# First layer's attention in a fused transformer kernel: heads in pairs, three banks for the first scores, constant rows by DMA

## The chip, the cores and the metric

The kernel runs on one core of a Trainium2 chip. The metric is the device time of one execution in microseconds, from first to last instruction. The engines are named as in the profile: PE (TensorE), DVE (VectorE), ACT (ScalarE), POOL (GpSimd), and SP (SyncE), which here only issues DMAs.

## The reference, cut to what matters

Two layers, each with an attention and a feed-forward part, on x of shape (4, 512, 256). Only the first attention's inner part is touched by the change:

```python
# B=4, S=512, H=16 heads of D=16; q from x, k and v from ctx_1024
scores = jnp.einsum('bshd,blhd->bhsl', q, k) / np.sqrt(D)
kvm = style_attention_mask[:, None, None, :]
scores = jnp.where(kvm > 0, scores, NEG)      # NEG = -1e9
attn = jax.nn.softmax(scores, axis=-1)
out = jnp.einsum('bhsl,blhd->bshd', attn, v)
```

All of it is float32. Behind it come the output projection, a mixture of 8 experts (top 2 of them), a second attention in a window of 128, and a quantised feed-forward part.

## The kernel before

The program is a row of blocks with a barrier between them. `project_l0` computes q, k and v and stores them in DRAM scratch, q and k each as a high part (rounded to the fast matmul format) and a low part (the rest). `attend_l0` is the block of this change. `finish_l0` divides by the softmax's sums and projects.

`attend_l0` works in 16 groups (4 batches of 4 groups), each of 4 heads. For one group:

- SP loads `qs` and `ks` (128 rows: high and low parts of q and k in four combinations of 16 rows each, a row for the mask in two parts, two rows for the maximum; the free axes are 4 heads and 512 positions) and `vs` (L397, L403, L404). Four buffers rotate.
- **First scores**: 16 matmuls (`s1`, L466), one for each head and query tile of 128. Each gives 128 queries by 512 keys in a PSUM bank, and DVE reduces it to minus the row's maximum (`maxima`, L552). Two banks rotate, so a matmul waits for the reduction two before it.
- **The maximum's way back**: when all 16 are reduced, DVE splits them in two parts and transposes them (`split_max`, L557 to L560), and SP writes them as two more rows of `qs` with 8 small DMAs (`put_max`, L413). Only then can the second scores of this group start (`max_in`, L472).
- **Second scores**: for each key tile of 128 (a *step*, four in a group) 4 matmuls (`s2`, L474) with keys on the partitions and the maximum subtracted by the extra rows; ACT takes the exponential in two instructions of two heads (L516); 4 matmuls with `vs` (`PV`, L501; a column of ones gives the sums) add to the output bank. After four steps ACT copies the bank to `attnT` (L531).

PE's order is written out by hand. While group i goes through its four steps, PE does the first scores of group i + 2 between them (`AHEAD = 2` groups), four in each step. Group i + 1's maxima are therefore complete before group i's first step. SP, between groups, does `put_max(i + 1)` and then loads group i + 3. POOL sets the constant rows of the first buffers at the start (L441 to L448), and issues, in step with PE, eight loads of expert weights (1 MB each, L453) and eight stores of zeros (L455) that later blocks need; the block ends when the last store of zeros has landed.

## Time and profile before

| | us |
|---|---|
| median of 3 runs | 1812.61 |
| lowest and highest | 1810.73, 1817.11 |
| span of the profiled execution | 1813.9 |
| `attend_l0`, from its first DMA issue to the first of the next block | 94.6 to 411.1 |

The profile is of one execution, whose span (1813.9 us from the first to the last instruction) is its own time to within what the runs differ. Durations below are from it. Busy time of an engine says how long it had an instruction at work, not that it set the pace; the pace is read from what each engine waited for. The granted clock is the share of TensorE's full clock (2.4 GHz) that it got in a stretch: 1.00 or 0.50 (1.2 GHz), or a mean of the two.

### The profile page before, as it was taken

Reading aid. Unit: us, or ns where it says so; the run is one execution under the profiler, and the core shown is the slowest. Engines: PE = TensorE matmul, PEld = TensorE weight load, DVE = VectorE, ACT = ScalarE, POOL = GpSimd, SP = SyncE. Lnnn points to the kernel's source line nnn. Section 1 sums busy time; section 2 is a strip of 40 time slices with the busy share of each in tenths; the row PEclk is TensorE's granted clock in tenths of the full one; section 3 lists DMA queues with packets and bytes.
Section 4 is the critical chain, followed back from the end, with each engine's and each line's share of the span. In section 5 each row is a group of like instructions: output and inputs, shape, how many; then the busy total and the mean of one; then the engine's idle time right before and its main releaser. Section 6 shows DMA issues by size and latency. Waiting matters only on the chain. (4 is left out here: it accounts for less than half of the span.)

```text
span 1813.9 us, 22116 instructions
## 1 busy us (share of the span) xinstructions
PE 1308.6 (72%) x6866; PEld 901.7 (50%) x6867; DVE 871.9 (48%) x1582; ACT 607.8 (34%) x1100; POOL 345.5 (19%) x283
## 2 busy tenths in 40 slices
PE   3728888875508999999207888889889788495018
PEld 1413333324505676676105667667667666374017
DVE  5246666623502222222474663664564565624971
ACT  0304554550102322322114453443453454134340
POOL 0030000000060000000471340332232133000800
PEclk8958999997658999999658999999999999798559
DMA  4764868825821001000520110110110110000001
GB/s 146 260 94 61 157 111 142 140 71 115 279 91 54 32 32 35 32 32 29 188 67 24 48 36 25 35 47 1 47 36 25 35 36 24 0 0 0 0 0 47
DMA packets 76663, 119.37 MB, mean 66 GB/s; under 512 B 11960, under 2 KB 49208, under 8 KB 75320
## 3 DMA queue, kind: packets, MB, share of 16 engines
q1 hardware_dynamic: 68328, 91.47, 21.6%
q0 software_dynamic: 8272, 27.01, 4.6%
q8 instruction: 46, 0.75, 0.2%
q14 instruction: 17, 0.14, 0.0%
HBM read 71.98 MB, written 29.29 MB: 56 GB/s over the span
## 5 line engine op out<-in xcount | busy, mean ns | idle before, releaser
L1157 POOL TENSOR_TENSOR pr<-pr,inv 128x512 f32<-128x512 f32 (+1 forms) x128 | 159.2, 1253 | 391.2 <-DVE inv L1351 391.2
L552 DVE TENSOR_REDUCE nmax<-psum 128x1 f32<-128x512 f32 x256 | 164.8, 687 | 101.0 <-PE psum L466 100.5
L1288 ACT ACTIVATE pr<-psum,nmax 128x256 f32<-128x256 f32 (+1 forms) x256 | 132.9, 526 | 222.3 <-DVE nmax L1346 222.3
L516 ACT ACTIVATE probs<-psum 128x1024 f32<-128x1024 f32 x128 | 129.5, 1025 | 176.7 <-PE psum L474 176.7
L466 PE MATMUL psum<-ks,qs 126*128 126x512 f32 x256 | 117.2, 513 | 46.9 <-DMA vs<-v_scr 35.2
L1202 PE MATMUL psum<-k_hilo,q_hilo 128*128 128x256 f32 (+1 forms) x256 | 105.0, 410 | 63.3 <-DVE k_hilo L1338 56.8
L875 PE MATMUL psum<-w_all,xT 128*128 x312 | 143.2, 602 | 1.0 <-DVE xT L928 0.7
L892 PE MATMUL psum<-w_all,hidT 128*128 x624 | 141.2, 379 | 0.4 <-ACT hidT L917 0.4
L1346 DVE TENSOR_REDUCE nmax<-psum 128x2 f32<-128x512 f32 (+1 forms) x128 | 105.4, 823 | 67.9 <-PE psum L1205 66.3
L1371 DVE COPY prT<-psum 128x512 f32<-128x512 f32 (+1 forms) x128 | 103.8, 811 | 49.8 <-PE psum L1216 49.8
L892 PEld LDWEIGHTS psum<-w_all,hidT 128*128 128x128 f32 x624 | 115.6, 190 | 15.2 <-issue 1.2
L466 PEld LDWEIGHTS psum<-ks,qs 126*128 126x128 f32 x256 | 47.8, 203 | 144.6 <-DVE nmax L552 101.3
L917 ACT ACTIVATE hidT<-psum 128x512 f32<-128x512 f32 x78 | 42.4, 595 | 222.5 <-PE psum L882 222.5
L1517 PE MATMUL psum<-wdT,gate 128*128 128x256 f32 x192 | 43.6, 391 | 101.6 <-ACT gate L1539 101.6
L935 DVE TENSOR_TENSOR hid<-psum,b_all 128x512 f32<-128x512 f32 x78 | 54.0, 692 | 124.5 <-PE psum L875 124.5
L474 PE MATMUL psum<-qs,ks 128*128 128x512 f32 x256 | 85.9, 422 | 21.5 <-DMA vs<-v_scr 18.4
L1216 PE MATMUL psum<-ident,pr 128*128 128x128 f32 x640 | 95.4, 282 | 6.9 <-DVE prT L1371 6.9
L1227 PE MATMUL psum<-prT,v 128*64 128x128 f32 x1280 | 99.8, 286 | 0.2
L1202 PEld LDWEIGHTS psum<-k_hilo,q_hilo 128*128 128x128 f32 x256 | 50.8, 198 | 83.8 <-issue 73.7
L1517 PEld LDWEIGHTS psum<-wdT,gate 128*128 128x128 f32 x192 | 37.7, 197 | 107.4 <-ACT gate L1539 102.0
L1216 PEld LDWEIGHTS psum<-ident,pr 128*128 128x128 f32 x640 | 79.6, 147 | 15.4 <-issue 8.6
L875 PEld LDWEIGHTS psum<-w_all,xT 128*128 128x128 f32 x312 | 57.2, 194 | 59.2 <-issue 59.2
(262 smaller groups left out, 2410.0 us busy)
## 6 DMA issues: line engine op xcount, KB each, us to landing
q_lohi<-q_hilo SPq DMA_DIRECT2D x64, 256.0 KB, 3.6
qs<-q_scr SPq DMA_DIRECT2D x64, 128.0 KB
ks<-k_scr SPq DMA_DIRECT2D x64, 128.0 KB
w_all<-in_w POOLq DMA_DIRECT2D x8, 1024.0 KB, 6.4
w_all<-in_w SPq DMA_DIRECT2D x8, 1024.0 KB, 12.1
xs_scr<-zeros POOLq DMA_DIRECT2D x8, 624.0 KB, 7.4
xs<-xs_scr SPq DMA_DIRECT2D x39, 128.0 KB, 2.0
ys_scr<-y POOLq DMA_DIRECT2D x39, 128.0 KB, 2.0
```

Of the source, the lines that this page charges most:

```text
L466: nc.tensor.matmul(ps_s1[:, s % 2], qs[n][0:R_MAX, j, t * P:(t + 1) * P], ks[n][0:R_MAX, j, :], start=True, stop=True).then_inc(s1_psum, 1)
L516: nc.scalar.activation(probs[:, c % 2, 2 * half:2 * half + 2], ps_s2[:, 2 * half:2 * half + 2], ACT.Exp).then_inc(probs_ready, 1)
L552: v.tensor_reduce(nmax[:, n, s:s + 1], ps_s1[:, s % 2], AX.X, ALU.max, negate=True).then_inc(s1_max, 1)
L875: last = nc.tensor.matmul(ps_h[:, half], xT[:, k], w, start=k == 0, stop=k == KC - 1)
L892: last = nc.tensor.matmul(ps_y, hidT[:, m], w, start=m == 0, stop=m == MH - 1)
L1157: nc.gpsimd.tensor_tensor(pr[:, qt, :, 0:w], pr[:, qt, :, 0:w], inv[:, qt].unsqueeze(2).to_broadcast([P, 2, w]), ALU.mult).then_inc(s["p_r ...
L1202: mm(out, xa[:, n, a, qt * P:(qt + 1) * P], ya[:, n, a, k0 * P:k0 * P + w], start=True, stop=False)
L1216: last = nc.tensor.transpose(psum[:, 4 + a, c * P:(c + 1) * P], pr[:, qt, a, c * P:(c + 1) * P], ident[:])
L1227: last = mm(psum[DH1 * a:DH1 * (a + 1), 6, qt * P:(qt + 1) * P], vv[:, k0 + c, p * P + a * DH1:p * P + (a + 1) * DH1], prT[:, u % 2, a, c ...
L1288: last = nc.scalar.activation(pr[:, qt, a, 0:w], psum[:, 2 * (u % 2) + a, 0:w], ACT.Exp, bias=nmax[:, qt, a:a + 1], accum_out=sums[:, qt, ...
L1346: v.tensor_reduce(nmax[:, qt], psum[:, 2 * (u % 2):2 * (u % 2) + 2, 0:w], AX.X, ALU.max, negate=True).then_inc(s["max_ready"], 1)
L1371: v.tensor_copy(prT[:, u % 2, :, 0:w], psum[:, 4:6, 0:w]).then_inc(s["t_read"], 1)
```

## The change

`attend_l0` is rewritten; nothing else changes.

- A matmul's rows are halved. `qs` and `ks` hold two heads one above the other: rows 0 to 51 for one, rows 64 to 115 for the other. Three combinations (high by high, high by low, low by high) stand for the four of before. A first score uses 50 rows, a second score 52. Successive matmuls alternate between the halves.
- Three PSUM banks rotate for the first scores (two before), four hold second scores, one the output (two before).
- PE runs 24 first scores ahead of the steps (32 before), that is one and a half groups.
- DVE only reduces and transposes. The split in two parts goes to POOL. DVE transposes group i's maxima after the third reduction of group i + 1.
- The constant rows come by DMA from a small tile of ones, four DMAs for each of the four buffers. A group's load is 15 DMAs (10 before).
- SP loads all four buffers before the first `put_max`.
- All loops are unrolled. POOL issues the weights and zeros behind its own splits, the last two pairs right after group 15's split.

```diff
--- before.py
+++ after.py
@@ -340,246 +340,198 @@
 def attend_l0(nc, psum, q_scr, k_scr, kneg_scr, v_scr, attnT, w1_dram, w1_all, w1_in, xs_scr):
...
     NGRP = B * NG0
-    AHEAD, NBUF = 2, 4
-    R_MASK, R_MAX, R_ALL = 4 * DH0, P - 2, P
-    LOADS = 2 * 4 + 1 + 1
+    NBUF, NP = 4, G0 // 2
+    HALF = P // 2
+    R_MASK, R_MAX, R_END = 3 * DH0, 3 * DH0 + 2, 3 * DH0 + 4
+    NFILL = G0 * TPB
+    AHEAD = NFILL + NFILL // 2
+    S1_BANKS, S2_FIRST, O_BANK = 3, 3, 7
+    HALVES = range(2)
+    LOADS = 16 * (2 * 3 * 2 + 2 + 1)
+    CONSTS = 16 * 4
     MAX_IN = 16 * 2 * 4
...
-        qs = [sb(f"qs{n}", [R_ALL, G0, S], F32R) for n in range(NBUF)]
-        ks = [sb(f"ks{n}", [R_ALL, G0, S], F32R) for n in range(NBUF)]
+        qs = [sb(f"qs{n}", [P, NP, S], F32R) for n in range(NBUF)]
+        ks = [sb(f"ks{n}", [P, NP, S], F32R) for n in range(NBUF)]
         vs = [sb(f"vs{n}", [P, TPB, G0 * SLOT]) for n in range(NBUF)]
...
+        ones = sb("ones_rows", [2, NP, S])
+        nmax = sb("nmax", [P, NBUF, NFILL])
+        mparts = sb("mparts", [P, 2, 2 * NFILL], F32R)
+        mpartsT = sb("mpartsT", [P, NBUF, 2 * NFILL])
         probs = sb("probs", [P, 2, G0, S])
...
-        ps_s1, ps_s2, ps_o = psum[:, 0:2], psum[:, 2:6], psum[:, 6:8]
...
+        def rows(tile, h, first, last):
+            return tile[HALF * h + first:HALF * h + last]
         @block.sync
         def _(sp):
...
+            def constants(n):
+                for h in HALVES:
+                    sp.dma_start(rows(qs[n], h, R_MASK, R_MAX).bitcast(F32), ones[:]).then_inc(loaded[n], 16)
+                    sp.dma_start(rows(ks[n], h, R_MAX, R_END).bitcast(F32), ones[:]).then_inc(loaded[n], 16)
+            def load(i):
+                n, (b, g) = i % NBUF, divmod(i, NG0)
+                if i >= NBUF:
+                    sp.wait_ge(pv_done, (i - NBUF + 1) * TPB)
+                for tile, scr, order in ((qs[n], q_scr, (0, 0, 1)), (ks[n], k_scr, (0, 1, 0))):
                     for r, part in enumerate(order):
...
+                        for h in HALVES:
+                            src = scr[part, b].rearrange("(g p h d) n -> g h d p n", p=NP, h=2, d=DH0)[g, h]
+                            sp.dma_start(rows(tile, h, r * DH0, (r + 1) * DH0).bitcast(F32), src).then_inc(loaded[n], 16)
+                for h in HALVES:
+                    neg = kneg_scr[b, g].unsqueeze(1).to_broadcast([2, NP, S])
+                    sp.dma_start(rows(ks[n], h, R_MASK, R_MAX).bitcast(F32), neg).then_inc(loaded[n], 16)
+                sp.dma_start(vs[n][:], v_scr[b, g].rearrange("t p n -> p t n")).then_inc(loaded[n], 16)
+            def put_max(i):
+                n = i % NBUF
                 sp.wait_ge(maxT_ready, i + 1)
...
+                for h in HALVES:
+                    dst = rows(qs[n], h, R_MAX, R_END).bitcast(F32).rearrange("r j (t c q) -> r c (j t) q", c=4, q=32)
                     for c in range(4):
...
-            for i in range(AHEAD + 1):
-                load_rows(i, i)
-            for i in range(AHEAD + 1):
-                sp.wait_ge(rows_set[i], 2)
-                sp.wait_ge(pool_set, i + 1)
-                load_mask_v(i, i)
...
-                        sp.wait_ge(pv_done, i * TPB + FREE)
...
+                        first = 32 * c + 16 * h
+                        sp.dma_start(dst[:, c], mpartsT[first:first + 16, n, :]).then_inc(max_in[n], 16)
+            load(0)
+            sp.wait_ge(ones_ready, 1)
+            constants(0)
+            for i in range(1, NBUF):
+                constants(i)
+                load(i)
+            for i in range(NGRP):
+                put_max(i)
+                if i and i + NBUF - 1 < NGRP:
+                    load(i + NBUF - 1)
         @block.gpsimd
         def _(pool):
...
-                pool.wait_ge(pv_done, e * (NGRP // E0 * TPB) + 2 * TPB + FREE)
...
+            def weights_and_zeros(e):
+                pool.dma_start(w1_all[:, e], w1_dram[e].rearrange("(k p) h -> p k h", p=P)).then_inc(w1_in, 16)
+                pool.dma_start(xs_parts[:, e], zeros[:]).then_inc(zeroed, 16)
+            for i in range(NGRP):
+                pool.wait_ge(s1_max, (i + 1) * NFILL)
+                if i >= 2:
+                    pool.wait_ge(maxT_ready, i - 1)
+                parts = mparts[:, i % 2].rearrange("p (h r m) -> p h r m", h=2, r=2)
+                m = nmax[:, i % NBUF].rearrange("p (h m) -> p h m", h=2)
+                nc.gpsimd.tensor_copy(parts[:, :, 0], m).then_inc(hi_ready, 1)
+                pool.wait_ge(hi_ready, i + 1)
+                nc.gpsimd.tensor_tensor(parts[:, :, 1], m, parts[:, :, 0].bitcast(F32), ALU.subtract).then_inc(parts_ready, 1)
+                if i >= 4 and i % 2 == 0 and i // 2 - 2 < E0:
+                    weights_and_zeros(i // 2 - 2)
+            for e in range(NGRP // 2 - 2, E0):
+                weights_and_zeros(e)
             pool.wait_ge(zeroed, 16 * E0)
         @block.tensor
         def _(pe):
...
+            def fill(f):
+                i, s = divmod(f, NFILL)
+                pt, h = divmod(s, 2)
+                p, t = divmod(pt, TPB)
+                n = i % NBUF
+                if s == 0:
+                    pe.wait_ge(loaded[n], CONSTS + (i // NBUF + 1) * LOADS)
+                if f >= S1_BANKS:
+                    pe.wait_ge(s1_max, f - S1_BANKS + 1)
+                nc.tensor.matmul(psum[:, f % S1_BANKS], rows(qs[n], h, 0, R_MAX)[:, p, t * P:(t + 1) * P], rows(ks[n], h, 0, R_MAX)[:, p, :],
+                                 start=True, stop=True).then_inc(s1_psum, 1)
+            def s2(i, c, p):
+                n = i % NBUF
+                if c == p == 0:
+                    pe.wait_ge(max_in[n], (i // NBUF + 1) * MAX_IN)
+                for h in HALVES:
+                    last = nc.tensor.matmul(psum[:, S2_FIRST + 2 * p + h], rows(ks[n], h, 0, R_END)[:, p, c * P:(c + 1) * P],
+                                            rows(qs[n], h, 0, R_END)[:, p, :], start=True, stop=True)
+                last.then_inc(s2_psum, 1)
+            def pv(i, c):
+                n = i % NBUF
+                if c == 0 and i:
+                    pe.wait_ge(o_read, i)
+                for j in range(G0):
+                    last = nc.tensor.matmul(psum[SLOT * j:SLOT * (j + 1), O_BANK], vs[n][:, c, SLOT * j:SLOT * (j + 1)],
+                                            probs[:, c % 2, j, :], start=c == 0, stop=c == TPB - 1)
+                last.then_inc(pv_done, 1)
+            for f in range(AHEAD):
+                fill(f)
+            for p in range(NP):
+                s2(0, 0, p)
+            done = AHEAD
+            for i in range(NGRP):
+                for c in range(TPB):
+                    step = i * TPB + c
+                    i2, c2 = divmod(step + 1, TPB)
+                    for p in range(NP):
+                        pe.wait_ge(probs_ready, step * NP + p + 1)
+                        if i2 < NGRP:
+                            s2(i2, c2, p)
+                        if p == NP - 1:
+                            pv(i, c)
+                        for f in range(done, min(done + 2, NGRP * NFILL)):
+                            fill(f)
+                        done += 2
         @block.scalar
         def _(act):
...
+            def exps(i, c, p):
+                step = i * TPB + c
+                act.wait_ge(s2_psum, step * NP + p + 1)
+                if p == 0 and step >= 2:
+                    act.wait_ge(pv_done, step - 1)
+                nc.scalar.activation(probs[:, c % 2, 2 * p:2 * p + 2], psum[:, S2_FIRST + 2 * p:S2_FIRST + 2 * p + 2], ACT.Exp).then_inc(probs_ready, 1)
+            def keep(i):
+                act.wait_ge(pv_done, (i + 1) * TPB)
+                nc.scalar.activation(attnT[:, i], psum[:, O_BANK], ACT.Copy).then_inc(o_read, 1)
+            for i in range(NGRP):
+                for c in range(TPB):
+                    exps(i, c, 0)
+                    if c == 0 and i:
+                        keep(i - 1)
+                    exps(i, c, 1)
+            keep(NGRP - 1)
         @block.vector
         def _(dve):
             v = nc.vector
...
-                chain.step(v.tensor_copy(mhi[:], nmax[:, n]))
...
-                chain.step(v.tensor_tensor(mparts[:, 16:32], nmax[:, n], mhi[:].bitcast(F32), ALU.subtract))
-                v.transpose(mpartsT[:, n], mparts[:]).then_inc(maxT_ready, 1)
...
+            v.memset(ones[:], 1.0).then_inc(ones_ready, 1)
+            def turn_max(i):
+                dve.wait_ge(parts_ready, i + 1)
+                v.transpose(mpartsT[:, i % NBUF], mparts[:, i % 2].bitcast(F32)).then_inc(maxT_ready, 1)
+            for f in range(NGRP * NFILL):
+                i, s = divmod(f, NFILL)
+                pt, h = divmod(s, 2)
+                at = h * (NFILL // 2) + pt
+                dve.wait_ge(s1_psum, f + 1)
+                v.tensor_reduce(nmax[:, i % NBUF, at:at + 1], psum[:, f % S1_BANKS], AX.X, ALU.max, negate=True).then_inc(s1_max, 1)
+                if i and s == 2:
+                    turn_max(i - 1)
+            turn_max(NGRP - 1)
...
```

What the change does to the order, in three places. First PE, at the end of group 0's steps. `qs1`, `ks1` belong to group 1 and `qs2`, `ks2` to group 2, whose first scores are L466 before and L455 after; the second scores are L474 and L464. Before, from the second scores of group 0's last key tile to the first ones of group 1:

```order
L474 MATMUL psum<-qs0,ks0 128x512 [waits probs_ready]
L474 MATMUL psum<-qs0,ks0 128x512
L501 MATMUL psum<-probs,vs0 32x512 x4
L465 REGISTER_ALU
L466 MATMUL psum<-ks2,qs2 128x512 [waits s1_max]
L465 REGISTER_ALU
L466 MATMUL psum<-ks2,qs2 128x512 [waits s1_max]
L494 ISA
L472 ISA [waits probs_ready]
L474 MATMUL psum<-qs1,ks1 128x512 [waits max_in1]
```

And after, from the last first scores of group 1 on:

```order
L455 MATMUL psum<-ks1,qs1 128x512 [waits s1_max] x2
L464 MATMUL psum<-qs0,ks0 128x512 [waits probs_ready]
L464 MATMUL psum<-qs0,ks0 128x512
L455 MATMUL psum<-ks2,qs2 128x512 [waits s1_max,grp_loaded2]
L455 MATMUL psum<-ks2,qs2 128x512 [waits s1_max]
L464 MATMUL psum<-qs0,ks0 128x512 [waits probs_ready]
L464 MATMUL psum<-qs0,ks0 128x512
L473 MATMUL psum<-probs,vs0 32x512 x4
L455 MATMUL psum<-ks2,qs2 128x512 [waits s1_max] x2
L464 MATMUL psum<-qs1,ks1 128x512 [waits max_in1,probs_ready]
```

Before, all of group 1's first scores stood ahead of group 0's steps; now the last two of them stand one step (four first scores of group 2) ahead of the matmul that waits for their maxima.

Second DVE, from its first reduction on. Before:

```order
L552 TENSOR_REDUCE nmax<-psum 128x1 [waits s1_psum] x16
L557 CAST mhi<-nmax 128x16 [waits s1_max]
L558 COPY mparts<-mhi 128x16 [waits a0_link]
L559 TENSOR_TENSOR mparts<-nmax,mhi 128x16
L560 STREAM_TRANSPOSE mpartsT<-mparts 128x32 [waits a0_link]
```

After:

```order
L520 MEMSET ones_rows 2x1024
L531 TENSOR_REDUCE nmax<-psum 128x1 [waits s1_psum] x19
L524 STREAM_TRANSPOSE mpartsT<-mparts 128x32 [waits mparts_ready]
L531 TENSOR_REDUCE nmax<-psum 128x1 [waits s1_psum] x16
```

The transpose stood behind reduction 16 and stands now behind reduction 19, and the three small operations ahead of it are POOL's.

Third SP, at the start of the block. Before:

```order
L397 DMA qs0<-q_scr 16x4x512 x4
L397 DMA ks0<-k_scr 16x4x512 x4
...
L403 DMA ks2<-kneg_scr 2x4x512 [waits pool_set,rows_set2]
L404 DMA vs2<-v_scr 128x4x128
L413 DMA qs0<-mpartsT 1x16x32 [waits maxT_ready,pool_set,rows_set3]
L413 DMA qs0<-mpartsT 1x16x32 x7
```

After:

```order
L392 DMA qs0<-q_scr 16x2x512 x6
L392 DMA ks0<-k_scr 16x2x512 x6
L395 DMA ks0<-kneg_scr 2x2x512 x2
L396 DMA vs0<-v_scr 128x4x128
L381 DMA qs0<-ones_rows 2x1024 [waits ones_ready]
...
L396 DMA vs3<-v_scr 128x4x128
L405 DMA qs0<-mpartsT 2x8x32 [waits maxT_ready]
L405 DMA qs0<-mpartsT 2x8x32 x7
```

The first `put_max` stood behind 30 DMAs (three groups, the first one's `vs` behind 25 others) and stands now behind 76 (four groups of 15 and 16 of ones, the first group's 15 at the head).

## Rows read from the trace of the kernel before

**Rows 1.** Costliest groups: line, engine, operation | busy, mean ns | idle before, releaser.
```profile
L552 DVE TENSOR_REDUCE nmax<-psum 128x1 f32<-128x512 f32 x256 | 164.8, 687 | 101.0 <-PE psum L466 100.5
...
L466 PE MATMUL psum<-ks,qs 126*128 126x512 f32 x256 | 117.2, 513 | 46.9 <-DMA vs<-v_scr 35.2 <-DVE nmax L552 3.5
```

**Rows 2.** Groups' stretches: us, busy (count) of PE, PEld, DVE, ACT, POOL; clock, DMA, GB/s.
```profile
264.10:279.30 15.20, 12.99 (x61) 5.05 (x59) 11.02 (x21) 7.66 (x8) 1.26 (x2) 1.00 0.66 89
...
sum 231.86, PE 205.23 PEld 86.83 DVE 152.79 ACT 120.92 POOL 9.18; mean PE 14.66 PEld 6.20 DVE 10.91 ACT 8.64 POOL 0.66
```

**Rows 3.** Timeline of one step: start, duration, instruction [idle before, releaser].
```profile
254.76 2.58 DVE L552 TENSOR_REDUCE nmax<-psum 128x1 f32<-128x512 f32 x4 [1.19 <-PE psum L466]
254.79 0.62 PE L474 MATMUL psum<-qs,ks 128*128 128x512 f32 x2
...
257.00 1.06 PE L501 MATMUL psum<-probs,vs 128*32 128x512 f32 x8
...
258.53 0.69 DVE L552 TENSOR_REDUCE nmax<-psum 128x1 f32<-128x512 f32 x1 [1.19 <-PE psum L466]
```

**Rows 4.** Waits in the block: line, releaser, us in total, times, longest.
```profile
PE psum L474 <- DMA vs<-v_scr: 18.4, 9, 2.9
```

**Rows 5.** Costliest groups, POOL alone: the smallest two-dimensional operation.
```profile
L1149 POOL TENSOR_SCALAR_AFFINE_SELECT band_f<-band_f 128x128 f32<-128x128 f32 x1 | 0.3, 293 | 0.0
```

**Rows 6.** Timeline around the last group, from its maxima to its end.
```profile
381.24 0.21 DVE L560 STREAM_TRANSPOSE mpartsT<-mparts 128x32 f32<-128x32 f32 x1
...
381.48 5.14 SPq L413 DMA_DIRECT2D qs<-mpartsT  x8
...
388.86 1.35 PE L474 MATMUL psum<-qs,ks 128*128 128x512 f32 x4 [2.73 <-DMA qs<-mpartsT]
...
400.88 0.60 ACT L531 ACTIVATE attnT<-psum 128x512 f32<-128x512 f32 x1 [1.27 <-PE psum L501]
```

**Rows 7.** Stretches behind the wait that ends at 388.86, as Rows 2.
```profile
389.70:393.00 3.30, 3.30 (x12) 1.03 (x11) 0.00 (x0) 1.83 (x2) 0.00 (x0) 0.50 0.00 0
393.20:396.20 3.00, 3.00 (x19) 0.96 (x21) 0.00 (x0) 2.94 (x4) 0.00 (x0) 1.00 0.00 0
```

**Rows 8.** Timeline of PE: a step begun behind a wait, and the next.
```profile
246.41 1.21 PE L474 MATMUL psum<-qs,ks 128*128 128x512 f32 x2 [2.15 <-DMA vs<-v_scr]
...
251.03 0.62 PE L474 MATMUL psum<-qs,ks 128*128 128x512 f32 x2
```

**Rows 9.** Timeline of SP and PE at the start of the block.
```profile
94.60 1.73 SPq L397 DMA_DIRECT2D qs<-q_scr  x4
...
104.14 1.83 SPq L397 DMA_DIRECT2D ks<-k_scr  x4
...
120.42 1.22 PE L466 MATMUL psum<-ks,qs 126*128 126x512 f32 x2 [35.15 <-DMA vs<-v_scr]
...
145.79 1.80 PE L474 MATMUL psum<-qs,ks 128*128 128x512 f32 x4
```

**Rows 10.** Two stretches at the start of the block, as Rows 2.
```profile
90.00:120.00 30.00, 0.00 (x0) 0.00 (x0) 7.21 (x8) 0.00 (x0) 15.54 (x9) 0.50 0.94 138
120.00:145.00 25.00, 21.04 (x31) 8.85 (x31) 19.84 (x34) 0.00 (x0) 0.00 (x0) 0.50 0.08 16
```

**Rows 11.** Timeline at the end of the block, and at the end of the next.
```profile
402.27 0.57 POOL L455 DMA_DIRECT2D xs_scr<-zeros  x1
...
411.06 0.56 SPq L604 DMA_DIRECT2D sums<-attnT  x1
...
459.62 0.48 DVE L643 SCALAR_TENSOR_TENSOR x_tok<-psum,xmask,x_tok 128x256 f32<-128x256 f32 x1 [1.24 <-PE psum L623]
460.59 0.40 SPq L693 DMA_DIRECT2D wr<-in_router  x1
```

**Rows 12.** The maximum's DMAs: issue in ns (min/median/max), landing in us.
```profile
L413 SPq DMA_DIRECT2D qs<-mpartsT x128: 503/589/1417, 134.4 to 386.0; - x128
...
DMA to landing us min/median/max: 1.6/1.8/6.0
```

More of the change, by code:

```diff
@@ L408, in put_max @@
+            def put_max(i):
+                n = i % NBUF
                 sp.wait_ge(maxT_ready, i + 1)
-                for part in range(2):
-                    dst = qs[n][R_MAX + part:R_MAX + part + 1].bitcast(F32).rearrange("r j (t c q) -> r c (j t) q", c=4, q=32)
+                for h in HALVES:
+                    dst = rows(qs[n], h, R_MAX, R_END).bitcast(F32).rearrange("r j (t c q) -> r c (j t) q", c=4, q=32)
                     for c in range(4):
-                        sp.dma_start(dst[:, c], mpartsT[32 * c + 16 * part:32 * c + 16 * part + 16, n, :]).then_inc(max_in[n], 16)
@@ L415, in _ @@
-            for i in range(AHEAD + 1):
-                load_rows(i, i)
-            for i in range(AHEAD + 1):
-                sp.wait_ge(rows_set[i], 2)
-                sp.wait_ge(pool_set, i + 1)
-                load_mask_v(i, i)
-            sp.wait_ge(rows_set[NBUF - 1], 2)
-            sp.wait_ge(pool_set, NBUF)
-            put_max(0, 0)
-            def body(i0, more):
-                for n in range(NBUF):
-                    i = i0 + n
-                    if more or n < NBUF - 1:
-                        put_max(i + 1, (n + 1) % NBUF)
-                    if more or n + AHEAD + 1 < NBUF:
-                        sp.wait_ge(pv_done, i * TPB + FREE)
-                        load(i + AHEAD + 1, (n + AHEAD + 1) % NBUF)
@@ L436, in _ @@
-            turns(sp, body)
+                        first = 32 * c + 16 * h
[10 more added lines that the diff above has]
+                    load(i + NBUF - 1)
@@ L507, in _ @@
-            turns(pe, body)
+            def fill(f):
[9 more added lines that the diff above has]
+                                 start=True, stop=True).then_inc(s1_psum, 1)
@@ L509, in _ @@
         @block.scalar
         def _(act):
-            def exps(step, c):
-                for half in range(2):
-                    act.wait_ge(s2_psum, step * 2 + half + 1)
-                    if half == 0:
-                        act.wait_ge(pv_done, step - 1 + FREE)
-                    nc.scalar.activation(probs[:, c % 2, 2 * half:2 * half + 2], ps_s2[:, 2 * half:2 * half + 2],
-                                         ACT.Exp).then_inc(probs_ready, 1)
-            exps(0, 0)
-            exps(1, 1)
@@ L522, in body @@
-            def body(i0, more):
-                for n in range(NBUF):
-                    i = i0 + n
-                    exps(i * TPB + 2, 2)
-                    exps(i * TPB + 3, 3)
-                    if more or n < NBUF - 1:
-                        exps(i * TPB + 4, 0)
-                        exps(i * TPB + 5, 1)
-                    act.wait_ge(pv_done, (i + 1) * TPB + FREE)
-                    nc.scalar.activation(attnT[:, bass.ds(i, 1)].rearrange("p a n -> p (a n)"), ps_o[:, n % 2], ACT.Copy).then_inc(o_read, 1)
@@ L533, in _ @@
-            turns(act, body)
+            def exps(i, c, p):
[7 more added lines that the diff above has]
+                nc.scalar.activation(attnT[:, i], psum[:, O_BANK], ACT.Copy).then_inc(o_read, 1)
@@ L563, in _ @@
-            maxima(0, 0, 0, 16)
-            split_max(0, 0)
-            chain.close()
-            for i in range(1, AHEAD):
-                maxima(i, i, 0, 16)
-            def body(i0, more):
-                for n in range(NBUF):
-                    i = i0 + n
-                    ahead = more or n + AHEAD < NBUF
-                    if more or n < NBUF - 1:
-                        split_max(i + 1, (n + 1) % NBUF)
-                    if ahead:
-                        maxima(i + AHEAD, (n + AHEAD) % NBUF, 0, 16)
@@ L578, in _ @@
-            with dve.Fori(0, NGRP // NBUF - 1) as t:
-                chain.loop(t, NBUF * 3)
-                body(t * NBUF, True)
-                chain.end(NGRP // NBUF - 1)
-            body(NGRP - NBUF, False)
+            v.memset(ones[:], 1.0).then_inc(ones_ready, 1)
[10 more added lines that the diff above has]
+                    turn_max(i - 1)
```

104 lines of the change are left out of this document (4 added, 100 removed).

## Prediction

> **What bounds the kernel now.** I read first the costliest groups. DVE's reductions of the first scores (L552) are the largest group of all, and DVE stood idle 101 us ahead of them, nearly all for PE's first scores (L466) [rows 1]. So neither engine is full in this block. The stretches by group show 14 periods that sum to 231.86 us, 16.56 us each, with PE busy 14.66, DVE 10.91 and ACT 8.64 [rows 2]. In one step of the timeline DVE does four reductions in 2.58 us, waits 1.19 us, and the next round starts 3.77 us after the last (254.76 to 258.53); meanwhile PE does second scores, PV (1.06 us) and, between them, first scores that wait for one of two banks [rows 3]. That is a ring: PE in order, two banks, DVE. Four steps of 3.77 us are 15.1 us, which the period from 264.10 shows [rows 2]. The rest of the mean, 1.5 us a group, goes with waits of PE for a group's load: nine, 18.4 us in all [rows 4]. The maximum is hardly waited for (once, 2.73 us [rows 6]): it has almost a whole group to come back.
>
> **The pace without the new wait.** A third bank and shorter ways for PE break the ring. DVE then needs 4 x 0.645 = 2.58 us a step [rows 3], and that is the floor; 3.77 us is the ceiling, if the halves don't run side by side and PV still makes DVE idle. I take 2.9, near the floor, since with three banks one score lies ready while PV runs for 1.06 us. The trace shows no pair of matmuls in different halves of the rows, so their overlap has no row: two second scores take 0.62 us one behind the other [rows 3], side by side a little over half of it. This would be 8 x 0.2 = 1.6 us of PE for a group's second scores, and as much for its first ones, none on DVE's path.
> The Trainium skill, "TensorEngine Tiling (Array Packing)", under "Performance Considerations" (PSUM Bottleneck), warns that tiling speeds TensorE and leaves the reading of PSUM as the limit. If the matmuls set the pace, the pairs would take 3.2 us off every group; by this rule and by the reductions' row they give DVE's pace and no more.
>
> **The maximum's way back is now short of time.** In PE's new order the last first scores of group i + 1 stand one step ahead of group i + 1's second scores, with four first scores of group i + 2 between. But the maximum's way takes: POOL's two small operations (0.29 us is the nearest row, 128 x 128 elements [rows 5]; twice that and the hand-overs, under 1 us), hidden, because DVE transposes only after the third reduction of the next group, whose matmul stands behind PV in the step; then the transpose; then eight DMAs on SP; then their landing. In the last group before, where nothing covers it, this is seen whole: the transpose ends at 381.45, SP issues from 381.48 to 386.62 (0.64 us each), and PE starts the second scores at 388.86 [rows 6]. 7.4 us from transpose to PE. Issues of 503 to 1417 ns (median 589) and landings of 1.6 to 6.0 us (median 1.8) say that this is the normal price and that more is possible [rows 12].
> PE is in order, so for that time no second scores, no exponentials, no PV; DVE reduces three more banks and stops.
>
> **Period of a group**, from the start of its second scores to those of the next. Three steps finish the next group's first scores. The first of them runs in part at half clock: behind the wait that ends at 388.86, PE has a granted clock of 0.50 until 393 and 1.00 after [rows 7], and in the middle of the block a step begun behind a wait of 2.15 us took 4.62 us (246.41 to 251.03 [rows 8]) where 3.77 is normal, 0.85 more. With DVE's slack gone I charge 1.3: 4.2 + 2.9 + 2.9 = 10.0 us. In the fourth step the third first score comes behind PV, at 2.4, its matmul and reduction take 0.4 + 0.69, the transpose 0.21 [rows 6]: 3.7 us. Then 7.4. Sum 21.1 us against 16.56.
> The wait seen by PE is about 8 us of it, fifteen times (groups 1 to 15). The Trainium skill, "TensorE: Matmul & The Clock Gate", section on HAM oscillation, describes this: a loop that waits for DMA between short bursts begins each burst slow. By it the 1.3 us come fifteen times; were it at one wait alone, the sum would be 18 us less.
>
> **The start** gains. Before, group 0's `vs` is the DMA that PE waits for, until 120.42, behind three groups of rows; second scores begin at 145.79 [rows 9]. Now group 0 comes first: 19 DMAs of about 0.45 us (20 in 9.54 us from 94.60 to 104.14 [rows 9]) end at 103, and PE starts near 105. Its 24 first scores end by 122. But the first `put_max` stands behind 76 DMAs: 94.6 + 76 x 0.45 = 128.8. The bytes would allow it (4.3 MB at 138 GB/s [rows 10], 31 us, 126). With 5.1 us of issues and 2.1 us of landing the second scores begin at 136.0, 9.8 us earlier. The memsets of POOL and DVE (15.5 and 7.2 us [rows 10]) that go were hidden behind the loads; they are worth nothing more.
>
> **The end** gains too. Before, ACT's last copy ends at 401.48 [rows 6], POOL issues the last zeros at 402.27, and the next block begins at 411.06, when they have landed; a block with nothing under way hands over in 0.5 us (460.10 to 460.59) [rows 11]. Now the last pairs go out some 20 us ahead. 9.1 us saved.
>
> **At nothing:** the load of 15 DMAs instead of 10. SP needs 15 x 0.45 + 5.1 = 11.9 us a group; the wait of PE hides it in 21.1, and the load, issued at the group's start, has over a group to land. If the wait were not there, SP at 11.9 would be the next bound, over DVE's 16 x 0.645 + 0.21 = 10.5. One output bank instead of two puts ACT's copy (0.6 us [rows 6]) ahead of an exponential, where ACT has room. Weights and zeros move in the same stretches as before.
>
> **Sum.** Second scores of group 0 at 136.0; fourteen periods of 21.1 are 295.4; the last is 1.9 shorter (the transpose of group 15 needs no third reduction): 19.2. Group 15 starts at 450.6. Its own end, from 388.86 to 401.48 before [rows 6], is the same work: 12.6. Then 0.5. The next block starts at 463.7 instead of 411.06: 52.6 us later. What follows is unchanged. On the profiled execution's 1813.9 us this gives 1866.5; the median of the runs is 1.3 us lower: 1865. Each microsecond of the period is worth 15.
>
> **Rivals.**
> *The clock stays at half.* Between 120 and 145 PE was busy 21 of 25 us and yet at 0.50 all the time [rows 10]; a stretch with 8 us of waiting in 21 may be like it. Against: four steps without first scores got it back [rows 7]. A step then costs about 4.5 (the 4.62 of rows 8 was mostly such): 3 x 4.5 + 5.0 + 7.4 = 25.9, 72 us more, 1937. Halves that don't overlap lead the same way. 20%.
> *Short waits, full clock.* Steps at the floor with no surcharge: 3 x 2.6 + 3.4 + 7.4 = 18.6, 38 us less, 1828. The first row of what follows the wait speaks against it [rows 7]. 17%.
> *Faster: the eight DMAs are cheap.* They now write two rows of 8 pieces instead of one of 16, with fixed addresses. If SP issued them as it does `ks` and `vs` loads, 0.38 each (0.48 with gaps, rows 9), the way back falls to about 5.3; with steps at the floor and full clock the period is 16.5, and the kernel 69 us less, 1796. It turns where the period is below 17.6. Against: the issues of the last group, with fixed addresses too, cost 0.64 [rows 6]. 8%.
> *The wait isn't there at all* (DVE or SP bound at 10.5 to 11.9 us a group: 1706 to 1727). PE's order excludes it unless the way back takes under 3 us. 2%.
>
> **Numbers.** The forecast with its neighbours (1840 to 1890) 50%, half clock 20%, full clock 17%, faster 10% with the two last; 3% within 0.3% (5 us, about what three runs of this kernel tell from no change). Slower 87%. The range, 1822 to 1925, leaves out the faster cases and the slow half of the half-clock case.
>
> **What would show it.** In the new profile: PE's second scores (L464) waiting for `qs<-mpartsT` some fifteen times, 6 to 9 us each; ACT and DVE idle with it; clock 0.50 after each; 2.6 to 3.3 us a step otherwise; SP's maximum issues 5 us a group; second scores first at about 136; no gap of 9 us at the end. If PE waits for banks or loads instead, or if the period is under 17.6 us, I am wrong.

## The result, and the profile after

The changed kernel takes 1872.08 us (median of 4 runs, 1867.61 to 1877.35), the one before 1812.21 us beside it. The ratio is 1.033, with an interval of 1.030 to 1.035: slower by 60 us. The profiled execution has a span of 1866.0 us and a mean granted clock of 0.845, where the one before had 1813.9 us and 0.872.

The costliest groups of the page, and the waits in total, of the changed kernel (columns as in [rows 1] and [rows 4]):

```profile
L531 DVE TENSOR_REDUCE nmax<-psum 128x1 f32<-128x512 f32 x256 | 160.8, 682 | 181.5 <-PE psum L455 181.5
...
L464 PE MATMUL psum<-qs,ks 52*128 52x512 f32 x256 | 77.2, 524 | 138.4 <-DMA qs<-mpartsT 136.8
...
L455 PE MATMUL psum<-ks,qs 50*128 50x512 f32 x256 | 95.6, 555 | 33.0 <-DMA ks<-ones_rows 20.2
...
PE psum L464 <- DMA qs<-mpartsT: 136.8, 16, 17.3
```

DVE's reductions (L531, before L552 [rows 1]) take what they took. Their idle time rose from 101 to 181.5 us, put down to PE's first scores. But PE was not late because it was full: its second scores waited 136.8 us, in 16 groups of 16, for the maximum's DMAs (17.3 us of it at the block's start). A group in the middle of the block shows the order of events (timeline; the fence leaves out the rows between):

```profile
260.43 0.80 PE L464 MATMUL psum<-qs,ks 52*128 52x512 f32 x2 [7.85 <-DMA qs<-mpartsT]
...
262.01 1.94 PE L473 MATMUL psum<-probs,vs 128*32 128x512 f32 x8
...
264.35 0.40 PE L464 MATMUL psum<-qs,ks 52*128 52x512 f32 x2
...
267.00 0.50 PE L455 MATMUL psum<-ks,qs 50*128 50x512 f32 x2
...
267.34 0.40 PE L464 MATMUL psum<-qs,ks 52*128 52x512 f32 x2
...
267.54 2.48 DVE L531 TENSOR_REDUCE nmax<-psum 128x1 f32<-128x512 f32 x4 [0.51 <-PE psum L455]
...
270.49 2.48 DVE L531 TENSOR_REDUCE nmax<-psum 128x1 f32<-128x512 f32 x4 [0.46 <-PE psum L455]
...
274.04 0.20 DVE L524 STREAM_TRANSPOSE mpartsT<-mparts 128x32 f32<-128x32 f32 x1
...
274.27 5.21 SPq L405 DMA_DIRECT2D qs<-mpartsT  x8
...
280.66 0.80 PE L464 MATMUL psum<-qs,ks 52*128 52x512 f32 x2 [7.26 <-DMA qs<-mpartsT]
```

Read it as five pieces: 3.92 us for the first step (260.43 to 264.35, in part at half clock), 2.99 (to 267.34), 2.95 (to 270.29), 3.95 to the end of the transpose at 274.24, and 6.42 from there to PE. Sum 20.23 us. The steps are DVE's: 2.48 us of reductions, 0.46 to 0.51 idle. SP needs 5.21 us to issue eight DMAs, and that alone is most of the way back.

The stretches (as in [rows 2]) show the clock: the part behind the wait, the next, and the group's whole period.

```profile
257.50:264.00 6.50, 3.57 (x16) 1.22 (x16) 1.29 (x2) 1.02 (x1) 0.00 (x0) 0.50 0.20 76
264.30:271.00 6.70, 5.99 (x37) 2.15 (x35) 5.48 (x9) 5.38 (x7) 0.00 (x0) 1.00 0.40 111
...
260.40:280.70 20.30, 12.06 (x66) 4.38 (x66) 10.12 (x17) 8.47 (x9) 0.41 (x2) 0.84 0.19 54
```

PV takes 1.94 us in the first stretch and 1.06 in the second. The block's two ends, in the timeline:

```profile
105.74 1.22 PE L455 MATMUL psum<-ks,qs 50*128 50x512 f32 x3 [20.20 <-DMA ks<-ones_rows]
...
131.74 5.25 SPq L405 DMA_DIRECT2D qs<-mpartsT  x8
...
138.07 1.22 PE L464 MATMUL psum<-qs,ks 52*128 52x512 f32 x4 [17.26 <-DMA qs<-mpartsT]
...
439.46 0.74 POOL L425 DMA_DIRECT2D w_all<-in_w  x1
...
439.77 5.23 SPq L405 DMA_DIRECT2D qs<-mpartsT  x8
...
441.44 0.57 POOL L426 DMA_DIRECT2D xs_scr<-zeros  x1
...
452.16 1.22 PE L464 MATMUL psum<-qs,ks 52*128 52x512 f32 x4 [13.09 <-DMA qs<-mpartsT]
...
466.11 0.60 ACT L507 ACTIVATE attnT<-psum 128x512 f32<-128x512 f32 x1 [1.27 <-PE psum L473]
466.98 0.59 SPq L556 DMA_DIRECT2D sums<-attnT  x1
```

The middle waits were 7.2 to 7.6 us, and 7.8 to 8.2 in the six groups that had a pair of weights and zeros issued just ahead of their maximum; the last was 13.09. Behind that one the last group took 14.55 us (452.16 to 466.71), at a mean clock of 0.66. The next block begins at 466.98, 55.9 us later than before [rows 11]; what follows was 3.8 us shorter in this execution, which gives the spans' difference of 52.1. The medians differ by 60 because the profiled execution of the changed kernel was the shortest of its four.

### The profile page after: what moved, and what is told of

Its sections match the earlier page's. It is cut to its first block and busy times, and to the rows that moved or that the text cites. A ratio compares the mean times of both kernels' runs of the same rounds, so it can differ in the third digit from the quotient of the medians.

```text
span 1866.0 us, 21292 instructions
## 1 busy us (share of the span) xinstructions
PE 1267.8 (68%) x6866; PEld 871.2 (47%) x6867; DVE 851.8 (46%) x1527; ACT 606.4 (32%) x1100; POOL 338.2 (18%) x307
## 5 line engine op out<-in xcount | busy, mean ns | idle before, releaser
L531 DVE TENSOR_REDUCE nmax<-psum 128x1 f32<-128x512 f32 x256 | 160.8, 682 | 181.5 <-PE psum L455 181.5
L464 PE MATMUL psum<-qs,ks 52*128 52x512 f32 x256 | 77.2, 524 | 138.4 <-DMA qs<-mpartsT 136.8
L455 PE MATMUL psum<-ks,qs 50*128 50x512 f32 x256 | 95.6, 555 | 33.0 <-DMA ks<-ones_rows 20.2
L464 PEld LDWEIGHTS psum<-qs,ks 52*128 52x128 f32 x256 | 34.3, 237 | 151.9 <-issue 126.1
L455 PEld LDWEIGHTS psum<-ks,qs 50*128 50x128 f32 x256 | 41.2, 227 | 125.1 <-DVE nmax L531 98.6
```

The costliest lines, as they stand in the source:

```text
L455: nc.tensor.matmul(psum[:, f % S1_BANKS], rows(qs[n], h, 0, R_MAX)[:, p, t * P:(t + 1) * P], rows(ks[n], h, 0, R_MAX)[:, p, :], start=True ...
L464: last = nc.tensor.matmul(psum[:, S2_FIRST + 2 * p + h], rows(ks[n], h, 0, R_END)[:, p, c * P:(c + 1) * P], rows(qs[n], h, 0, R_END)[:, p, ...
L531: v.tensor_reduce(nmax[:, i % NBUF, at:at + 1], psum[:, f % S1_BANKS], AX.X, ALU.max, negate=True).then_inc(s1_max, 1)
```

## The experiments

Times are medians, ratios against the kernel before on the same chip. "Period" is the mean over groups 1 to 15 between their first PVs: 16.2 us before, 21.0 after.

### The order of PE: first scores two groups ahead

```
-    AHEAD = NFILL + NFILL // 2
+    AHEAD = 2 * NFILL
```

> PE runs 32 first scores ahead (two groups, as before the change) instead of 24; nothing else. Theory W (the maximum's way back is short of time): its transpose now comes a good three steps ahead of the second scores instead of at the wait itself, so the wait for the eight DMAs is covered. What is left is SP: it waits for the last PV of a group (1.7 us behind the group's start), issues a load (7.4 us) and then the maximum (5.3 us), which lands in 1.1 us: a period of about 15.6 us instead of 21.0, some 75 us less than the change, 1797 us; the first second scores stay at 138. Rival R (the change is slow by its halves of rows, the clock or the third bank, and the wait is only where it shows): little gained, above 1860 us.

Measured: 1805.26 us, 0.9968 (0.9955 to 0.9981). Period 17.2 us. So one number of the order is worth 67 us (1872 less 1805) and takes the whole loss back, to 0.3% under the kernel before. The cause of the loss is shown: the maximum had too little of PE's order before it. The period is still longer than before the change (17.2 against 16.2); the block's start, 8.0 us earlier than before, and its end, 8.3 us shorter, make up for that. Nor is the period the 15.6 that was expected, and PE still waits:

```profile
PE psum L464 <- DMA qs<-mpartsT: 67.1, 15, 12.3
...
SPq L392 <- PE psum L473: 57.1, 12, 5.6
...
SPq L405 <- DVE mpartsT L524: 23.8, 3, 9.2
```

The first row is PE's, the others SP's queue. SP is rarely held by the transpose (L405, 3 times), but 12 times by a load (L392) that waits for the PV that frees its buffer. SP is in order: the maximum of the next group stands behind that load. The wait has moved from the data to the queue. Turning the two round on SP is the next run:

```
+            put_max(0)
...
                 load(i)
-                put_max(i)
+                put_max(i + 1)
```

> 32 first scores ahead, and SP writes group i + 1's maximum before it loads group i + 3, as in the kernel before. The ring is then: load 7.4, landing 2, the next group's first three first scores and the transpose 3, maximum 5.3: 17.7 us a period, with PE waiting for loads and not for the maximum. So about the time of ahead32, within 15 us of it: the order of SP's work moves the wait from one to the other and does not remove it. If loads were not in a ring: a period of 12.7 us (SP's own work), 1740 us.

Measured: 1831.66 us, 1.010 (1.0075 to 1.0124), 26 us worse than `ahead32` where less than 15 was expected. The second scores' wait shrinks (27.7 us, 12.5 of it at the start), and PE waits for loads instead:

```profile
PE psum L457 <- DMA vs<-v_scr: 54.0, 13, 5.8
...
PE psum L466 <- DMA qs<-mpartsT: 27.7, 7, 12.5
```

In neither order did the one queue serve both in time.

### A shorter way back for the maximum

```
-                for h in HALVES:
+                for h in HALVES[:1]:
...
+            def put_max_half(i):        # on ACT, behind the group's last exponentials
+                act.wait_ge(maxT_ready, i + 1)
+                for c in range(4):
+                    act.dma_start(dst[:, c], mpartsT[first:first + 16, n, :]).then_inc(max_in[n], 16)
```

> Of the eight DMAs that write a group's maximum, SP issues four and ACT's queue the other four, behind the group's last exponential. Theory W: the way back is a sum of issues on one queue, eight at 0.65 us, so that half of them side by side takes 2.6 us off the 6.4 us between transpose and second scores, fifteen times: 39 us less than the change, 1833 us. Rival L (the landing or a shared DMA engine sets the way back, not the issues): within 10 us of the change.

Measured: 1865.81 us, 1.0306 (1.0283 to 1.033), only 6 us better than the change, with intervals that overlap, where 39 us were expected. By its number this is the rival L. The timeline shows two kinds of groups. Where no weights go beside the maximum, the way back did get shorter:

```profile
273.57 2.68 SPq L405 DMA_DIRECT2D qs<-mpartsT  x4
273.58 2.58 ACTq L515 DMA_DIRECT2D qs<-mpartsT  x4
...
277.69 0.79 PE L464 MATMUL psum<-qs,ks 52*128 52x512 f32 x2 [4.99 <-DMA qs<-mpartsT]
```

The transpose ends at 273.54: 4.15 us to PE instead of 6.42. Where a pair of weights and zeros was issued just ahead, it did not:

```profile
289.51 0.74 POOL L425 DMA_DIRECT2D w_all<-in_w  x1
...
291.49 2.66 SPq L405 DMA_DIRECT2D qs<-mpartsT  x4
291.50 2.58 ACTq L515 DMA_DIRECT2D qs<-mpartsT  x4
298.64 0.80 PE L464 MATMUL psum<-qs,ks 52*128 52x512 f32 x2 [8.02 <-DMA qs<-mpartsT]
```

The transpose ends at 291.46: 7.18 us to PE, and the changed kernel has 7.0 to 7.3 in such groups. In both kernels PE starts 9.0 to 9.3 us after the weights' issue in each of them, though the maximum's last issue ended 3.9 to 4.6 us ahead of PE here and 1.8 to 2.1 us ahead there. So in these groups the landing beside 1.6 MB sets the way back, as L has it. Eight groups gained 2.0 to 2.7 us each, 18 us together, and the others nothing; 6 us of the 18 arrived. PE's timeline and one stretch show where the rest is:

```profile
259.57 1.93 PE L473 MATMUL psum<-probs,vs 128*32 128x512 f32 x8
...
264.16 1.93 PE L473 MATMUL psum<-probs,vs 128*32 128x512 f32 x8
...
258.00:277.60 19.60, 14.38 (x64) 4.99 (x64) 10.12 (x17) 8.57 (x9) 0.41 (x2) 0.67 0.22 56
```

Two PVs take 1.93 us, and the step between them 4.59. A second slow step, 1.65 us more, stands behind the wait in eight of the fourteen middle groups, in the changed kernel in one; the mean clock of these groups is 0.75 instead of 0.78. Most of what the wait gave, the clock took. That is a reading of the rows; the next runs try to hold the clock by force.

```
                 if c == p == 0:
+                    if i >= 3:                      # clock_kept: if i, and 24 of them
+                        for _ in range(31):         # results that nothing reads
+                            nc.tensor.matmul(psum[:, S2_FIRST], ks row tile, qs row tile, start=True, stop=True)
                     pe.wait_ge(max_in[n], ...)
```

> Ahead of each wait for the maximum (from group 1 on) PE does 24 more second-score matmuls of the last group into a bank that is free then; their results are not used. At full clock they take 5.3 us and end inside the wait. Theory W with the surcharge of the half clock: no 0.50 behind the waits, the step after a wait takes 2.9 instead of 3.9 us, 1.0 to 1.5 us a period, 15 to 22 us less than the change, 1852 us. If the clock is down when they start (24 x 0.43 = 10 us) they make the wait longer and the run slower, first in group 1. Rival: the step after the wait is slow for another reason (cold start of the pipeline of engines): no gain.

Measured: 1874.74 us, 1.0357 (1.0299 to 1.0415): missed, no gain. In the middle of the block the 24 matmuls lasted 5.62 us from 257.26, PE then stood idle for 2.53 us, and the next PV took 1.94 us: half clock all the same. Two periods went the other way:

```profile
201.94:229.33 27.39, 27.29 (x90) 13.59 (x89) 9.64 (x17) 8.25 (x9) 1.97 (x4) 0.52 0.34 99
```

Here PE was busy 27.3 of 27.4 us and yet at half clock, so that the 24 matmuls outlasted the wait. The two periods cost 12 us against the change; eleven of the other thirteen were shorter than there, by 0.1 to 2.0 us. The cover was too short to say what a kept clock is worth. With 31:

> The changed kernel with 31 unused matmuls ahead of each wait from group 3 on (24 left PE idle for 2.5 us at the end of the wait, and the clock went to 0.50 there). 31 x 0.234 = 7.2 us at full clock, as long as the wait. If the half clock behind the wait is what idleness brings: the clock stays at 1.00 from group 3 on, the step behind the wait takes 2.9 to 3.0 us, 1.1 us a period and 14 us in all less than the change: 1858 us. If the clock falls all the same, the matmuls overrun the wait at 0.43 us each and the run takes over 1880 us.

Measured: 1857.4 us, 1.0289 (1.0258 to 1.0321), the time that was expected. Its timeline and stretches:

```profile
268.23 7.23 PE L464 MATMUL psum<-qs,ks 52*128 52x512 f32 x31
...
275.56 0.50 PE L468 MATMUL psum<-qs,ks 52*128 52x512 f32 x2
...
276.47 1.07 PE L477 MATMUL psum<-probs,vs 128*32 128x512 f32 x8
...
258.00:276.00 18.00, 16.97 (x93) 9.17 (x93) 9.88 (x17) 8.00 (x9) 0.41 (x2) 1.00 0.23 61
...
298.81:319.07 20.26, 18.85 (x98) 9.74 (x96) 9.95 (x18) 8.47 (x10) 0.41 (x2) 0.92 0.20 55
```

In the first stretch PE is busy 17 of 18 us, the clock stays at 1.00, and the first PV takes 1.07 us. But it held so in only six of the twelve middle periods that the matmuls cover; in the other six it was 0.91 or 0.92, as in the second stretch, with a slow step behind the wait in spite of them. Where it held, a period without weights is 18.6 us, against 20.3 in the changed kernel: the half clock costs 1.7 us a group, nearly all of it in the first step, which takes 2.2 us instead of 3.9 from its second scores to the next step's. The run's 14.7 us (11 us if each kernel is set against the one before that ran beside it) are for the most part this price in these six groups. Kept in all fifteen, the clock would give some 26 us of the 60, by an estimate from these periods; the rest is the wait itself. The expectation had 1.1 us a group in all thirteen, so that its total is right by luck.

This is the pattern that the Trainium skill describes in "TensorE: Matmul & The Clock Gate", section on HAM oscillation: a loop whose bursts end in a DMA wait starts each burst slow. Its rule agrees with the change's trace (the first PV behind each of the sixteen waits takes 1.9 us). Its advice, to arrange the loop so that PE stays at full clock, worked with 31 matmuls in six periods of twelve; that PE is busy was not enough by itself in the 27.39 us of `clock_kept` above.

### Do the halves run side by side?

```
-                pt, h = divmod(s, 2)
+                h, pt = divmod(s, NFILL // 2)
...
-                for h in HALVES:
+                for p in range(NP):
```

> Order of the heads changed so that successive first scores, and the two second scores of a pair, lie in the same half of the rows; the same matmuls otherwise. If halves run side by side only when they alternate, each pair costs 0.22 us more at full clock and 0.43 at half. Theory W: that is off DVE's path at full clock, but three pairs stand between the end of the wait and PV at half clock, so 1 to 2 us a period, 15 to 30 us more than the change. If the pairs do not overlap anyway: the same as the change.

Measured: 1924.27 us, 1.0632 (1.0599 to 1.0664), 52 us over the change, more than the 15 to 30 expected. The same work, only with neighbours in one half. Two second scores of one half take, at full clock:

```profile
275.12 0.62 PE L464 MATMUL psum<-qs,ks 52*128 52x512 f32 x2
```

as before the change [rows 3], and 0.40 us in alternating halves (267.34 above). So they do overlap. The rest of the excess goes with the clock (a reading of the rows): between 200 and 300 us it was 0.61, with the change 0.82. "TensorEngine Tiling (Array Packing)", "Key Properties", in the Trainium skill says that tiles can run their matmuls in parallel; 0.40 us for two against 0.62 is what this case shows of it.

### Was the last wait the weights' traffic?

```
-                if i >= 4 and i % 2 == 0 and i // 2 - 2 < E0:
-                    weights_and_zeros(i // 2 - 2)
+                if i >= 2 and i % 2 == 0:
+                    weights_and_zeros(i // 2 - 1)
```

(the last pair at group 13, none beside group 15's maximum)

> The changed kernel with the eight pairs of expert weights and zeros issued from group 2 on, so that none goes out with group 15's maximum (two pairs did, 3.2 MB). If these are why the last wait for the maximum took 13.1 us instead of some 7.3: 5 to 7 us less than the change, 1866 us. If not, the same as the change within 3 us.

Measured: 1870.24 us, 1.0315 (1.0289 to 1.0341). The last wait, group 15's, fell by more than was said:

```profile
456.67 1.22 PE L464 MATMUL psum<-qs,ks 52*128 52x512 f32 x4 [7.06 <-DMA qs<-mpartsT]
```

7.06 us instead of 13.09, so the two pairs beside it cost 6 us there, and the last period is 18.5 us instead of 24.6. But in total 1.8 us were gained, within the intervals of both, and in the profiled execution the block even ends 4.0 us later (470.98). The fourteen periods before the last one rose from 20.7 to 21.4 us on the mean, 10 us together. About 1.6 us of this is two more groups with a pair beside their maximum; the rest is five more steps at half clock. Whether the moved traffic brings these, or they fall otherwise from execution to execution, was not tested.

### A queue for the loads of `ks`

On top of `AHEAD = 2 * NFILL`, POOL's queue issues the eight `ks` and mask DMAs of a group, so that SP's is free for the maximum:

```
+            def load_k(i):
+                if i >= NBUF:
+                    pool.wait_ge(pv_done, (i - NBUF + 1) * TPB)
+                for r, part in enumerate((0, 1, 0)):
+                    for h in HALVES:
+                        pool.dma_start(rows(ks[n], h, r * DH0, (r + 1) * DH0).bitcast(F32), src).then_inc(loaded_k[n], 16)
```

> 32 first scores ahead, and the loads of ks with its mask rows go out on POOL's queue (8 DMAs a group, right behind POOL's split of the maxima), so that SP keeps 7 loads and the 8 DMAs of the maximum. Theory S (with 32 ahead the wait that is left is SP's chain: PV of the last group, load, maximum): SP's chain is now 1.7 + 3.5 + 5.3 + 1.1 = 11.6 us, as long as four steps of 2.94 (11.8): period 12 to 13 us, PE hardly waits for the maximum, 15 x 4.5 = 68 us less than ahead32: about 1740 us, well under the kernel before. Rival (the wait left in ahead32 is the landing, or DMA traffic): above 1790 us.

Measured: 1777.12 us, 0.9803 (0.9777 to 0.9829). Faster than both kernels, but not 1740. Against `ahead32` the block is 32 us shorter, and nearly half of this is its start: with the loads on two queues the first PV comes at 127.13 instead of 141.52. The period fell only from 17.2 to 16.0. In the middle of the block periods of 12.8 to 14.3 and of 18.3 to 18.9 us take turns. The timeline tells the two kinds apart:

```profile
201.46 5.42 SPq L404 DMA_DIRECT2D qs<-mpartsT  x8
...
203.52 0.75 POOL L438 DMA_DIRECT2D w_all<-in_w  x1
...
204.26 0.58 POOL L439 DMA_DIRECT2D xs_scr<-zeros  x1
...
211.80 0.80 PE L480 MATMUL psum<-qs,ks 52*128 52x512 f32 x2 [5.35 <-DMA qs<-mpartsT]
...
221.50 5.53 SPq L404 DMA_DIRECT2D qs<-mpartsT  x8
...
228.22 0.51 PE L480 MATMUL psum<-qs,ks 52*128 52x512 f32 x2 [1.70 <-DMA qs<-mpartsT]
```

From SP's last issue to PE it is 1.2 us in a group without weights (227.03 to 228.22) and 4.9 us with them (206.88 to 211.80): the few bytes of the maximum land behind 1.6 MB. In five groups like this one the way back is 10.3 to 10.5 us, in those without weights 6.4 to 6.8. So weights and zeros were sent one at a time, one in every group:

```
+                if i >= 1:
+                    item(i - 1)      # even: weights, odd: zeros
```

> As k_on_pool, but the expert weights and the zeros go out one at a time, weights behind one group's load and zeros behind the next one's, the last zeros behind the start of group 15; in k_on_pool a pair goes out every second group, and just the groups behind it waited 5 to 8 us for the maximum (periods of 12.8 and 18 in turn). Theory D (1.6 MB in the DMA engines together with a load hold up the landing of the maximum): half of it at a time, so waits of 2 us or less and the clock stays up: periods of 13 to 14 us, some 30 us less than k_on_pool: 1747 us. If the waits come from something else (SP's chain): the same as k_on_pool.

Measured: 1761.92 us (1758.77 to 1765.81), 0.9751 (0.973 to 0.9772); period 14.9. This is the best version: 47 us under the kernel before (1808.48 beside it), 110 under the change. It is 15 us better than `k_on_pool`, where 30 were expected: behind weights PE still waits 3.0 to 3.9 us and not 2, 35.5 us in all. The halved way back on top of it:

> As k_on_pool_spread, with four of the eight DMAs of the maximum issued from ACT's queue. It takes 2.6 us off the way back and puts 2.5 us of issues into ACT, which has 2.9 - 2.05 = 0.9 us a step to spare, 3.5 a group. If the way back still is late in most groups: 10 to 20 us less than k_on_pool_spread; if it is in time there: the same or up to 15 us more, for ACT's exponentials then come later.

Measured: 1782.5 us, 0.9844 (0.9811 to 0.9876), 20 us worse, outside both expectations; period 16.5. The timeline shows what was overlooked:

```profile
213.07 2.94 SPq L404 DMA_DIRECT2D qs<-mpartsT  x4
...
216.69 2.58 ACTq L534 DMA_DIRECT2D qs<-mpartsT  x4
```

ACT's queue is in order too. Its four DMAs stand behind the group's last exponentials and leave 3.6 us after SP's, so that the way back is 7.4 us in most groups (here from 213.04 to 220.46), where without the halving it was 8.1 to 9.0 behind weights and 6.4 to 6.8 behind zeros. PE's waits are 36.9 us in all, hardly more than 35.5. The rest goes with TensorE's clock, by a reading of the rows alone: it was 0.70 or less in eight of the fourteen periods between the first PVs of groups 1 and 15, in `k_on_pool_spread` in none (0.77 to 1.00).

The third bank alone, `S1_BANKS = 2` in `k_on_pool`:

> As k_on_pool, but two banks rotate for the first scores, as before the change; the third is not used. It prices the third bank where the maximum is not waited for. If the third bank is what took a step from 3.77 to 2.94 us: 64 x 0.6 to 0.8 = 38 to 53 us more than k_on_pool. If the shorter pairs of matmuls did it: under 10 us more.

Measured: 1818.63 us, 0.9987 (0.9951 to 1.0024), 41.5 us over `k_on_pool`. At full clock a step takes 3.53 us (PV at 244.87 and 248.40) against 2.94, so the third bank is worth 0.59 us a step. It is not worth 64 times that: in `k_on_pool` the last step of a group waits for the maximum in any case, and its periods at full clock are 12.8 us against 14.2 here, 1.4 us a group or 23 us in all. Four of this kernel's ten runs (1798.55 to 1802.17) lie just so far above `k_on_pool`. The six others (1818.57 to 1825.67) go with the clock: in the profiled one, the longest, it was 0.50 to 0.54 in eight of fifteen periods, and a step then takes 5.19 us, with three banks 4.59. The 41.5 us are therefore the bank and the clock together.

## Why the prediction was right, and where it was not

- **What bounded the kernel before.** The ring of two banks: `k_on_pool_2banks` shows it in the changed order, where the step is 3.53 us with two banks and 2.94 with three. The 0.24 us up to the 3.77 of before may be PE's shorter pairs; no run takes them by themselves.
- **A step.** Forecast 2.9, measured 2.94 to 2.99, DVE's reductions plus 0.5.
- **The wait.** Forecast about 8 us, fifteen times; measured 7.2 to 8.2 in the middle groups. `ahead32` shows that PE's order makes it.
- **The way back.** Forecast 7.4 us from transpose to PE, measured 6.4 where no weights go beside it. The term was taken from the last group before [rows 6], whose landing was a long one: 2.2 us there, 1.2 here. That group too had a pair of weights and zeros issued just ahead of its maximum:

```profile
379.67 0.70 POOL L453 DMA_DIRECT2D w_all<-in_w  x1 [32.99 <-PE psum L501]
```

PE started 9.2 us behind this issue, as it does in such groups of the changed kernel, six of the fourteen, where the way back is 7.0 to 7.3 us. The prediction did not reckon with this traffic in its row. Together with the other pieces, fourteen periods were 20.68 us on the mean, not 21.1, 5.9 us less in all.
- **The surcharge of half clock.** The first step took 3.92 us, forecast 4.2. The surcharge in it is larger than forecast, 1.7 us instead of 1.3 (`clock_kept_long`), and the step without it shorter, 2.2 instead of 2.9, since PE waits for no bank in it. The two errors nearly cancel.
- **The start.** Second scores at 138.07, forecast 136.0; PE at 105.74, forecast 105. 76 DMAs took 0.48 us each, which is what the prediction's own row gives (20 in 9.54 us); it rounded to 0.45, and that is the 2.1 us.
- **"Weights and zeros move in the same stretches as before", at nothing.** This step failed. Two pairs, 3.2 MB, go out with group 15's maximum, and PE waited 13.09 us instead of 8. The last period was 24.56 us, where the sum had 19.2: 5.4 us. `weights_earlier` takes the delay away (7.06 us), and `k_on_pool` shows it with single pairs at every second group.
- **The last group's own end.** Counted as before, 12.6 us; it took 14.55, and the first three PVs behind the wait took 1.8 to 1.9 us each, where before the change one did. 2 us more. The row was taken over as the same work, and the clock was not.
- **The end.** The gap of 9 us is gone (466.71 to 466.98), as forecast.

The terms together: +2.1, -5.9, +5.4, +2.0 and -0.2 give 467.1, within rounding the measured 466.98 where 463.7 was forecast. The time of 1865 us was 7 us under the median, inside the range. Part of its nearness is luck: middle periods forecast 5.9 us too long hid a last period forecast 5.4 us too short.

Of the rivals, half clock throughout (25.9 us a period) did not come, but `same_half` at 24.5 is nearly it. Full clock is what `clock_kept_long` makes in half of its periods. Their 18.6 us are the rival's sum to the decimal, but not piece by piece (a first step of 2.2 us and others of 2.94, where the rival has 2.6; a way back of 6.3 instead of 7.4). The cheap DMAs are refuted: 0.61 us or more each at L405, 5.2 us for eight.

## What to carry to other kernels

Before an engine's order is changed, follow each value that leaves it and comes back, and count the work in the order between the two: here next to nothing lay between, and 7 us were needed. Then look at the queue that carries the value, since a wait for a buffer in it, or bulk traffic beside it, takes the room back. Shorten the part that ends last: in the groups with bulk traffic a faster issue of the maximum moved nothing. A row taken over from the old kernel carries what ran beside it there, so look for that before the row goes into a sum. A part that is faster by itself (halves, a third bank) shows only once no wait stands behind it: with it the kernel was 60 us slower, and with the order and the queues put right 47 us faster.

## What was not expected of the hardware

- A shorter wait gave little: where the way back fell from 6.4 to some 4.2 us (`max_two_queues`, eight groups), 18 us in all, 6 us arrived, and the mean clock fell from 0.78 to 0.75.
- The eight small DMAs of the maximum landed with the bulk beside them: with one pair (1.6 MB) issued just ahead, PE started 9.0 to 9.3 us behind the weights' issue in all twelve such middle groups of the changed kernel and of `max_two_queues`, whether the last small DMA had been issued some 2 us before or some 4.5. In `k_on_pool` the landing goes from 1.2 to 4.9 us.
- TensorE can stay at half clock though it is busy: for 31 us (197 to 228) in `clock_kept`, without a gap, for a period of 17.9 us without a gap in `k_on_pool` (282.28 to 300.13, clock 0.52), and from 120 to 145 us before the change [rows 10].
- The cost of issuing a tiny DMA does not follow its size: 0.61 us on SP for 16 partitions of 128 bytes, against 0.42 for a load of 64 KB (the medians of L405 and L392 in the changed kernel).
